# Decoder of two layers: second self attention's output product in three products of split parts, rows split first in the first self attention, feed-forward's raw weights issued by SyncE

**Trace summary.** The page is one execution under the profiler, slowest core; times in us unless marked ns, Lnnn a source line. Parts: engine busy times, 40 slices in busy tenths (PEclk is TensorE's granted clock), DMA queues, the critical chain, the costliest instruction groups (busy, mean ns, idle before and its releaser), DMA issues. The chain is left out here.

```text
span 3372.7 us, 47754 instructions
## 1 busy us (share of the span) xinstructions
PE 2988.1 (89%) x16274; PEld 2015.9 (60%) x16274; DVE 1621.0 (48%) x3128; ACT 1270.7 (38%) x3276; POOL 627.1 (19%) x701
## 2 busy tenths in 40 slices
PE   6999958888883899999979987899999999899998
PEld 4676623333231777777745554788888888544443
DVE  5556556766770321111136665566667666311222
ACT  2434406655562211111125553455565555211111
POOL 1000031223222000000010011333333333110332
PEclk9999979988995999999989998999999999899999
DMA  1000057775653200000010011011121110522342
GB/s 63 25 25 19 13 142 136 143 153 128 147 118 103 84 14 13 14 13 14 7 47 25 25 57 56 32 45 50 60 79 51 51 50 26 191 63 88 105 177 75
DMA packets 129471, 229.71 MB, mean 68 GB/s; under 512 B 17061, under 2 KB 34789, under 8 KB 129296
## 3 DMA queue, kind: packets, MB, share of 16 engines
q1 hardware_dynamic: 98352, 174.73, 18.9%
q0 software_dynamic: 13936, 31.98, 3.2%
q10 hardware_dynamic: 17008, 20.67, 1.9%
HBM read 167.68 MB, written 61.00 MB: 68 GB/s over the span
## 5 line engine op out<-in xcount | busy, mean ns | idle before, releaser
L1407 DVE TENSOR_REDUCE x_minus_max<-banks 128x2 f32<-128x1024 f32 x256 | 308.1, 1222 | 157.6 <-PE banks L1473 155.7
L1355 ACT ACTIVATE x_probs<-banks 128x512 f32<-128x512 f32 x512 | 272.4, 597 | 148.5 <-PE banks L1491 134.5
L580 ACT ACTIVATE a_probs<-banks,a_minus_max 128x128 f32<-128x128 f32 (+1 forms) x512 | 208.4, 430 | 97.0 <-DVE a_minus_max L665 96.4
L1491 PEld LDWEIGHTS banks<-x_stacked_q,x_stacked_k 53*128 53x128 f32 x512 | 64.0, 200 | 208.6 <-issue 156.5
L1491 PE MATMUL banks<-x_stacked_q,x_stacked_k 53*128 53x512 f32 x512 | 160.3, 526 | 28.5 <-ACT x_probs L1355 24.4
L2236 POOL TENSOR_TENSOR x_probs<-x_probs,x_inverse 128x512 f32<-128x512 f32 x128 | 133.1, 1040 | 266.5 <-DVE x_inverse L2442 266.5
L2300 ACT ACTIVATE x_probs<-banks,x_minus_max,x_rroot 128x256 f32<-128x256 f32 x256 | 142.9, 566 | 87.5 <-DVE x_minus_max L2408 87.5
L665 DVE TENSOR_REDUCE a_minus_max<-banks 128x2 f32<-128x512 f32 (+1 forms) x192 | 131.5, 685 | 84.2 <-PE banks L821 71.3
L1473 PE MATMUL banks<-x_stacked_k,x_stacked_q 51*128 51x512 f32 x512 | 135.3, 479 | 40.8 <-DVE x_whole L1424 12.9
L3071 PE MATMUL banks<-m_w,m_xT 128*128 x368 | 167.3, 598 | 3.2 <-issue 3.2
L1823 DVE TENSOR_TENSOR f_hT<-banks,f_silu 128x256 f32<-128x256 f32 (+1 forms) x88 | 37.2, 424 | 268.6 <-ACT f_silu L1736 268.6
(11 more groups left out here) (384 smaller groups left out, 7780.7 us busy)
## 6 DMA issues: line engine op xcount, KB each, us to landing
x_parts_dram<-x_parts SPq DMA_DIRECT2D x16, 1024.0 KB, 6.0
x_x<-x_after SPq DMA_DIRECT2D x24, 512.0 KB, 4.2
x_stacked_k<-x_parts_dram SPq DMA_DIRECT2D x96, 128.0 KB
x_stacked_q<-x_parts_dram SPq DMA_DIRECT2D x96, 128.0 KB
x_after<-a_z SPq DMA_DIRECT2D x16, 512.0 KB, 2.7
x_z<-x_after SPq DMA_DIRECT2D x16, 512.0 KB, 6.6
x_heads_dram<-x_heads_out SPq DMA_DIRECT2D x32, 256.0 KB, 4.7
x_after<-x_z SPq DMA_DIRECT2D x16, 512.0 KB, 3.4
```

Source lines behind the costliest of these rows:

```text
L580: ins = act.activation(probs[:, n % 3, i * width:(i + 1) * width], psum[uses.bank(use)][:, i * width:(i + 1) * width], ACT.Exp, bias=minus ...
L1355: act.activation(probs[:, n % 8, :], psum[at.bank(f"exp{n}")], ACT.Exp, scale=SCALE)\
L1407: dve.tensor_reduce(minus_max[:, c % 2, h % 4:h % 4 + 2, t], at.pair(use), AX.X, ALU.max, negate=True)\
L1491: ins = pe.matmul(psum[at.bank(use)], stacked[1][u][rows, h // 2, s * P:(s + 1) * P].bitcast(F32R), stacked[0][u][rows, h // 2, :].bitcast ...
```

**Old kernel.**

| | before |
|---|---|
| time, median of 3 | 3384.73 us (3370.05 to 3385.86) |
| the profiled execution's own time | 3374.49 us |
| its span | 3372.7 us |
| TensorE busy | 2988.1 us, 89% |
| VectorE busy | 1621.0 us, 48% |
| ScalarE busy | 1270.7 us, 38% |
| mean granted TensorE clock | 0.953 of full |

**Task.**

```python
x = _layernorm(x + _L0_attn_ref(x, L0_attn_q_out, L0_attn_k_out, L0_attn_v_out, L0_attn_w_out), axis=-1)
x = _layernorm(x + _L0_xattn_ref(x, ctx_2048, ...), axis=-1)
x = _layernorm(x + _L0_ffn_ref(x, L0_ffn_W_router, L0_ffn_W_gate, L0_ffn_W_up, L0_ffn_W_down, ...), axis=-1)
x = _layernorm(x + _L1_attn_ref(x, L1_attn_W_dq, ..., L1_attn_W_o), axis=-1)
x = _layernorm(x + _L1_xattn_ref(x, ctx_2048, ...), axis=-1)
x = _layernorm(x + _L1_ffn_ref(x, ...), axis=-1)
...
def _L0_ffn_ref(...):        # 8 experts of rank 8 on top of dense weights, DFF = 1376
    gate = x @ W_gate + _lora(x, sA_gate, sB_gate, scale) + _expert_lora(x, A_gate, B_gate, w, scale)
    up = x @ W_up + _lora(x, sA_up, sB_up, scale) + _expert_lora(x, A_up, B_up, w, scale)
    hidden = jax.nn.silu(gate) * up
    return hidden @ W_down + _lora(hidden, ...) + _expert_lora(hidden, ...)
...
def _L1_attn_ref(...):       # 16 heads of 32, rank 128 in the middle
    cq = _layernorm(x @ W_dq, q_ln_g, q_ln_b)
    Q = cq @ W_uq
    ckv = _layernorm(x @ W_dkv, kv_ln_g, kv_ln_b)
    KV = ckv @ W_ukv
...
    attn = jax.nn.softmax(scores, axis=-1)
    o = jnp.einsum('bhqk,bhkd->bhqd', attn, v)
    o = o.transpose(0, 2, 1, 3).reshape(B, S, D)
    return o @ W_o.T
```

**Modification.** There are three parts. In the second self attention the output product becomes `split_matmul`: 24 products of fp32r parts a sequence in place of 8 float32 ones, with `w_o` rounded by ScalarE and its rest made by VectorE once, and VectorE rounding and subtracting each of the four 128x256 blocks of `ctxT` in every sequence. In the first self attention VectorE rounds only `w_q` and then splits the first rows, ScalarE rounds the other three weights behind its copy of the transposed rows, and VectorE makes all four rests. In the feed-forward the 12 loads of raw weights move from ScalarE's queue to SyncE's, behind the loads of the first two sequences' rows.

```diff
--- before.py
+++ after.py
@@ -259,7 +259,7 @@
     core.nc.sync.dma_start(x_dst[b].rearrange("(j p) d -> p j d", p=P), norm.z[:, u]).then_inc(norm.stored[u], 16)
 
 
-def rows_in_and_out(core, norm, uses, x_src, x_dst, load_context=None, context_free=None):
+def rows_in_and_out(core, norm, uses, x_src, x_dst, load_context=None, context_free=None, behind_first=None):
 
 
     sp = core.nc.sync
@@ -273,6 +273,8 @@
         load_x(core, norm, x_src, u, u)
         if load_context:
             load_context(u, u)
+    if behind_first:
+        behind_first()
     with sp.Fori(0, TURNS - 1) as turn:
         for u in range(2):
             if load_context:
@@ -416,23 +418,23 @@
         probsT = sb("probsT", [P, 2, 4, 3 * P])
         spread = sb("spread", [P, 2, T])
         ctxT = sb("ctxT", [P, 4, T])
-        if not latent:
-            ctx_high = sb("ctx_high", [P, 4, T])
-            ctx_rest = sb("ctx_rest", [P, 4, T])
-            ctx_steps = sem("ctx_steps")
-
-        whole_w = {} if latent else {"q": w_q, "k": w_k, "v": w_v, "o": w_o}
+        ctx_high = sb("ctx_high", [P, 4, T])
+        ctx_rest = sb("ctx_rest", [P, 4, T])
+        ctx_steps = sem("ctx_steps")
+
+        whole_w = {"o": w_o} if latent else {"q": w_q, "k": w_k, "v": w_v, "o": w_o}
         high_w = {key: sb(f"w_{key}_high", [P, KC, D]) for key in whole_w}
         rest_w = {key: sb(f"w_{key}_rest", [P, KC, D]) for key in whole_w}
         loaded = {key: sem(f"w_{key}_loaded") for key in {**whole_w, "o": w_o}}
-        if not latent:
-            rounded = sem("w_rounded")
-            split_by = [sem("w_split_by_dve"), sem("w_split_by_pool")]
-
-        def split_of(key):
-
-            n = "qkvo".index(key)
-            return split_by[n // 2], n % 2 + 1
+        order = list(whole_w)
+        if order:
+            rounded_by_dve = sem("w_rounded_by_dve")
+            rounded_by_act = sem("w_rounded_by_act")
+            w_split = sem("w_split")
+
+        def first_of_all(turn, u):
+
+            return isinstance(turn, int) and turn == 0 and u == 0
         weights_loaded = sem("weights_loaded")
         k_cleared = sem("k_cleared")
         max_ready = sem("max_ready")
@@ -465,10 +467,7 @@
 
         block = ctx.enter_context(nc.Block())
 
-        def split_weight(engine, key):
-
-            engine.wait_ge(rounded, "qkvo".index(key) + 1)
-            subtract(engine, rest_w[key][:, :, :], whole_w[key][:, :, :], high_w[key][:, :, :]).then_inc(split_of(key)[0], 1)
+        by_act = [key for key in order if key != "q"]
 
         @block.sync
         def _(sp):
@@ -484,10 +483,6 @@
                 for j, key in enumerate(("q_b", "kv_b")):
                     pool.dma_start(beta[:, j:j + 1], weights[key].rearrange("(p a) -> p a", a=1)).then_inc(weights_loaded, 16)
             pool.memset(k_of_head[:, :, :], 0.0).then_inc(k_cleared, 1)
-            for key in ("v", "o"):
-                if key in whole_w:
-                    split_weight(pool, key)
-
             def front(turn, u, own):
                 if latent:
                     pool.wait_ge(low_steps, (own * 2 + u) * 4 + 4)
@@ -546,6 +541,10 @@
                 take_xT(turn, u, own)
                 if latent:
                     take_lowT(turn, u, own)
+                if first_of_all(turn, u):
+                    for key in by_act:
+                        act.wait_ge(loaded[key], 16)
+                        high_part_act(act, high_w[key][:, :, :], whole_w[key][:, :, :]).then_inc(rounded_by_act, 1)
 
             def sequence(turn, u, following):
                 b = turn * 2 + u
@@ -607,13 +606,24 @@
 
         @block.vector
         def _(dve):
-            for key in whole_w:
-                dve.wait_ge(loaded[key], 16)
-                high_part(dve, high_w[key][:, :, :], whole_w[key][:, :, :]).then_inc(rounded, 1)
-                if key in ("q", "k"):
-                    split_weight(dve, key)
+            if "q" in whole_w:
+                dve.wait_ge(loaded["q"], 16)
+                high_part(dve, high_w["q"][:, :, :], whole_w["q"][:, :, :]).then_inc(rounded_by_dve, 1)
+
+            def split_weights():
+                for key in order:
+                    if key == "q":
+                        dve.wait_ge(rounded_by_dve, 1)
+                    else:
+                        dve.wait_ge(rounded_by_act, by_act.index(key) + 1)
+                    subtract(dve, rest_w[key][:, :, :], whole_w[key][:, :, :], high_w[key][:, :, :]).then_inc(w_split, 1)
 
             def front(turn, u, own):
+                split_x(turn, u, own)
+                if first_of_all(turn, u):
+                    split_weights()
+
+            def split_x(turn, u, own):
 
                 b = own * 2 + u
                 if not latent:
@@ -694,8 +704,6 @@
                     wait_free(dve, f"R{c}.{u}", turn)
                     dve.tensor_tensor(ctxT[:, c, :], psum[uses.bank(use)][:, 0:T], spread[:, c % 2, :], ALU.mult)\
                         .then_inc(free[uses.bank(use)], 1)
-                    if latent:
-                        return
                     wait_free(dve, use, turn)
                     high_part(dve, ctx_high[:, c, :], ctxT[:, c, :]).then_inc(ctx_steps, 1)
                     dve.wait_ge(ctx_steps, b * 8 + (2 * c + 1))
@@ -729,7 +737,7 @@
 
             def wait_split(key):
 
-                pe.wait_ge(*split_of(key))
+                pe.wait_ge(w_split, order.index(key) + 1)
 
             def transpose_x(turn, u, own):
                 pe.wait_ge(norm.loaded[u], own * 16 + 16)
@@ -875,17 +883,8 @@
                 for t in range(TT):
                     use = f"y{t}.{u}"
                     wait_bank(pe, use, turn)
-                    if latent:
-                        pe.wait_ge(loaded["o"], 16)
-                        if t == 0:
-                            wait_free(pe, f"O3.{u}", turn)
-                    else:
-                        wait_split("o")
+                    wait_split("o")
                     for c in range(4):
-                        if latent:
-                            ins = pe.matmul(psum[uses.bank(use)][:, :], ctxT[:, c, t * P:(t + 1) * P], w_o[:, c, :],
-                                            start=c == 0, stop=c == 3)
-                            continue
                         if t == 0 and c >= 2:
                             pe.wait_ge(ctx_steps, b * 8 + (2 * c + 2))
                         ins = split_matmul(pe, psum[uses.bank(use)][:, :], [part[:, c, t * P:(t + 1) * P] for part in (ctx_high, ctx_rest)],
@@ -1671,7 +1670,13 @@
 
         @block.sync
         def _(sp):
-            rows_in_and_out(core, norm, uses, x_src, x_dst)
+            def load_raw():
+                for k in range(PARTS_OF_W):
+                    for key in ("gate", "up"):
+                        sp.dma_start(raw_part(key, k), weights[key].rearrange("(c p) n -> p c n", p=P)[:, :, columns(k)])\
+                            .then_inc(raw_loaded[k], 16)
+
+            rows_in_and_out(core, norm, uses, x_src, x_dst, behind_first=load_raw)
 
         @block.gpsimd
         def _(pool):
@@ -1696,11 +1701,6 @@
         def _(act):
             act.dma_start(w_first[:, :, :], weights["first"].rearrange("(c p) n -> p c n", p=P)).then_inc(first_loaded, 16)
             act.dma_start(bias[:, :], weights["bias"].rearrange("(a e) -> a e", a=1).broadcast_to([P, E])).then_inc(first_loaded, 16)
-            for k in range(PARTS_OF_W):
-                for key in ("gate", "up"):
-                    act.dma_start(raw_part(key, k), weights[key].rearrange("(c p) n -> p c n", p=P)[:, :, columns(k)])\
-                        .then_inc(raw_loaded[k], 16)
-
             def round_part(k):
 
                 act.wait_ge(raw_loaded[k], 32)
```

**After the run.** New time over old: 0.9962, so close to no change.

| | before | after |
|---|---|---|
| time, median of 20 | 3380.54 us (3364.91 to 3389.64) | 3368.78 us (3352.78 to 3378.59) |
| the profiled execution's own time | 3374.49 us | 3359.78 us |
| its span | 3372.7 us | 3357.9 us |

The ratio is 0.9962, 95% interval 0.995 to 0.9974: 12.8 us faster (0.0038 of 3380.5; interval 8.8 to 16.9 us). Neither profiled execution is a median one: the one before is 6.0 us faster than its kernel's median, the one after 9.0 us.

What follows compares the result with a forecast made beforehand. TensorE waits for other engines at two stage starts and shares the second self attention's loop with VectorE: -14.5 - 12 + 4 = -22.5 us, so 3362 us from 3384.73, with 3345 to 3374 in 8 of 10 cases.

Steps and rivals of the forecast that it cites:

- The first self attention's start: Start of the first self attention: TensorE's first product near 17 us instead of 31.57, 14.5 us less.
- The feed-forward's start: Start of the feed-forward: with SyncE issuing the loads, dense products start near 1092 instead of 1104, 12 us less.
- The second self attention: Output product 1.3 us shorter, loop 1.6 us longer per sequence, weight split 2 us once: about 4 us lost in all.
- The 3.0 us by which the prediction bounded that cost: Second self attention's loop: VectorE's added work costs at most the 3.0 us by which the first self attention's loop was longer.
- The slow case: Full 3.0 us lost in each of eight sequences, nothing gained at the feed-forward's start: 3382 us; within 0.5% had 0.27.
- splitting the output weight: Second self attention: splitting the output weight costs 2 us once.
- A clock that takes back the gain: Experiments' theory 2: granted clock takes back part of the gain in untouched stages, about 8 us; no chance given.
- the 23.6 us expected: Theory 1 for the change without its second self attention part: 14.6 + 9.0 = 23.6 us less, ratio 0.9930.
- "faster": Whole kernel: faster by over 0.5%, chance 0.70.

**Why the prediction was right in its direction and nearly twice the measured size.**

**The main cause.** The kernel became faster by 12.8 us (ratio 0.9962, interval 0.995 to 0.9974) because TensorE's waits at the start of two stages became shorter, and a product that was meant to be cheaper gave some of it back. Tried alone, the new order of the first self attention was 14.2 us faster (ratio 0.9958), SyncE's loads in the feed-forward 5.8 us faster (0.9983), and the split output product in the second self attention 6.4 us slower (1.0019, interval 0.3 to 12.5 us): -13.6 us in all, beside the -12.8 us measured for the whole. Without the split output product the same change is 24 us faster (0.9929). The prediction said 22.5 us less. The changed stages show 22.2 us less in the two profiled executions, and the time doesn't; where the difference goes is in part open (see the sum, below).

**The first self attention's start: right, with half of the reason unsaid.** The prediction said that TensorE waits because VectorE splits the rows behind all weights, and would start near 17 us. It starts at 16.94 us in place of 31.57; the two row operations took 0.69 and 1.23 us and the weight's rest 2.28 us, as the prediction had put them. It did not say why the same subtraction of the rows had taken 5.40 us at this start before. That one and the rounding of the output weight (5.27 us) ran while GpSimd made rests (19.71 to 24.20 and 25.37 to 30.24 us); alone they take 1.23 and 1.22 us. So 8.2 of the 14.6 us are time that these two operations took beyond that; the two other profiled kernels in which GpSimd made rests show the same (5.40 and 5.42 us for the subtraction, 5.52 and 5.45 us for the rounding). The change removes this time in two ways at once, by the order and by leaving GpSimd nothing to subtract, and no run parts the two.

**The feed-forward's start: right in kind, too large.** With SyncE issuing the weights' loads, the prediction put the first dense product 12 us sooner. The first dense product came 10.3 us sooner in its stage (18.9 us behind the rows' load in place of 29.2), and the first sequence ended 9.0 us sooner. Two things were missed. ScalarE could round the first pieces only 15.4 us after the rows' load (1081.71 - 1066.32), where the prediction had 13.5. And TensorE now idles 6.30 us between the low-rank and the dense product, and behind that wait its granted clock is 0.50, which is 1.2 GHz, for the first 3.0 us of dense products (14 of them). Before, the low-rank product led straight into them, and they had the full 2.4 GHz (25 in 3.02 us). The Trainium skill describes this pattern in "TensorE: Matmul & The Clock Gate", section "HAM oscillation — how this bites in real kernels": a wait for data between bursts of products makes the next burst start cold. The trace agrees, with 0.50 against 1.00 of the clock. The stage as a whole was 12.3 us shorter, near the 12 us of the prediction by luck: the other 3.3 us came in later sequences, which the moved loads don't reach (a sequence took 75.8 or 77.4 us in both kernels, the longer time more often before). With SyncE's loads alone the stage gained 9.3 us.

**The second self attention: right, and for the stated reason.** The prediction said 1.3 us less for the output product and 1.6 us more for the loop ahead of it, in every sequence, since VectorE's extra work stands there. At full clock the product went from 6.87 to 5.67 us (-1.20) and the stretch from the first scores to the product from 28.6 to 30.2 us (+1.66). With VectorE's work removed and the 24 products kept the stretch was 28.3 us; with VectorE's work kept and the product float32 it was 30.4 us. So it is the 0.29 and 0.42 us operations on each block, ahead of the copies that TensorE waits for: the wait of the transposes behind VectorE rose from 3.9 to 13.1 us in the stage. The 3.0 us by which the prediction bounded that cost were, as it said, in part a lower clock: in the first self attention, which has this work in both kernels, the loop took 26.8 us at full clock (25.0 here without the low-rank product), and 28.1 us where the clock fell. The slow case that it built on them is also added up wrongly: eight times 3.0 less 1.3 us is 13.6 us and not 10, so 3386 us in place of 3382; it would still have been no change.

**One term that wasn't there.** The prediction counted 2 us once for splitting the output weight at the start of that stage. The rest of the weight was ready at 1720.70, and the key product for VectorE's next copy at about 1721.1: the first scores came 28.1 us behind the rows' load, before 28.8 us. It cost nothing.

**One term that was not foreseen.** In that stage the granted clock falls in places where it does not in the kernel before. Stretches of 1.7 us of the kernel after, around and behind a wait of 1.13 us for VectorE's copy that ends at 1874.99 (length, busy times of PE, PEld, DVE, ACT and POOL, then the granted clock, the share of DMA, GB/s):

```profile
1874.60:1876.30 1.70, 0.92 (x6) 0.62 (x6) 1.58 (x5) 1.52 (x7) 0.00 (x0) 1.00 0.00 0
1876.30:1878.00 1.70, 1.54 (x18) 0.58 (x16) 0.88 (x2) 0.66 (x3) 0.00 (x0) 0.64 0.00 0
1878.00:1879.70 1.70, 1.70 (x12) 1.69 (x9) 1.51 (x4) 0.00 (x0) 0.00 (x0) 0.50 0.00 0
1879.70:1881.40 1.70, 1.53 (x12) 1.29 (x10) 0.99 (x4) 1.23 (x3) 0.00 (x0) 0.86 0.00 0
1881.40:1883.10 1.70, 1.30 (x18) 0.91 (x19) 0.72 (x2) 0.31 (x1) 0.00 (x0) 1.00 0.00 0
```

The clock goes from full to half (1.2 in place of 2.4 GHz) for some 4 us, and the sequence's loop takes 31.5 us in place of 30.2. This happened at 180 and at 270 us of the stage, in the kernel after and in the one with the split product alone, and in the first 300 us of the stage, behind its start, in none of the kernels without VectorE's extra work. With that work and the float32 product it happened once there, at 275 us. So it goes with the waits behind VectorE and not with the split products. The first self attention shows it in the kernel before: two loops of 28.1 us, at 248 and 299 us, have stretches at 0.75 to 0.91 of the clock, while the one that starts at 100.64 and holds a wait of 1.03 us stays at 1.00 throughout. That the waits cause it is likely, but they don't do so every time, and no run shows it by itself. Two such loops (2.6 us) and the 3.7 us that eight sequences of 0.46 us make are 6.3 us, beside the stage's +5.0; but the unchanged stage itself took 383.5 to 388.9 us in four kernels, so one pair of executions proves little here. Over the kernels profiled it averages 389.0 us with the split product and 385.4 us without it.

**The sum.** The prediction's -22.5 us is what the changed stages show in the two profiled executions: -14.9, -12.3 and +5.0, together -22.2 us. That the two agree so closely is in part luck, by the 3.3 us above; averaged over the kernels with and without each part the stages give -14.5, -10.8 and +3.6, together -21.7 us. The whole kernel measured -12.8 us, and the interval (8.8 to 16.9) doesn't reach that sum. In the profiled pair the untouched stages were 7.4 us longer together, the first cross attention 6.2 us. That stage's length is not the change's doing as far as the runs tell: it took 633.0 us before and 631.4, 640.9, 638.4, 645.3, 643.7 and 640.0 us in the six other kernels timed, and in two of them (640.9 and 638.4) it and all that runs ahead of it are as before. With the first self attention's new order it averages 639.9 us over five kernels and without it 637.4 over three, less apart than either group is spread. A clock that takes back the gain was the rival explanation. The change without its second self attention part is 24 us faster (17 to 31), where its two stages show 26.0 us less in the trace. A clock that takes back 8 of the 23.6 us expected would leave 15.6, 1 us outside the interval; one that takes back less is not excluded. What stays open is where at least 5 us of the whole change's stage gains are lost (16.9 at most against 22.2 in the trace). Without VectorE's work on the blocks, but with the 24 products, the kernel was 42 us faster (37 to 48), 29 us more than the whole change, though the stage shows only 16.3 us of it. Both gaps would close if VectorE's work cost more in a usual execution than in the profiled one, but no trace shows that, and timed alone the part cost 6.4 us where its stage shows 6.0.

The time lay in the range, at 3368.78 us for 3345 to 3374, and only 7 us from the 3362 us predicted. That is in part luck: the prediction counted from 3384.73 us, the median of three, and over 20 runs the kernel before took 3380.54 us; counted from there it would have been 11 us off. At 0.38% the change stayed under the 0.5% for which it had given "faster" a chance of 0.70.

**What to carry to other kernels.**

A product of split parts moves work from TensorE to the engine that makes the parts: before splitting, look at what that engine's queue holds at the point, since 0.7 us of VectorE ahead of a copy that TensorE waits for cost more (1.66 us a sequence) than 24 shorter products gained (1.20 us). At a stage's start, order the work by who waits for it: the operand needed first, then the parts of later ones; and let no compute engine that has early work issue a long row of loads. Read each part of a combined change from its own stage, and time the parts one by one; here two gained 24 us together and the third cost 6.4 us when timed alone. And compare an operation's duration at a start with its duration later: where a subtraction takes 5.40 us and then 1.23 us seven times, ask what ran beside it.

**What was not expected of the hardware.**

24 products of 512 columns took 5.67 us, 0.236 us each. By the Trainium skill, "TensorE: Matmul & The Clock Gate", section "Wait — 56ns, not 53.3ns?", back-to-back products of 512 columns start 215.7 ns apart at the full clock, which would be an estimate of 5.18 us; the measured 5.67 us decides.

The first cross attention, unchanged in all eight kernels profiled, lasted 631.4 to 645.3 us at a mean granted clock of 0.84 to 0.86. A stage that varies by 14 us by itself hides a difference of 10 us in one profiled execution.

VectorE's subtraction of 128x1024 took 5.40 us while GpSimd subtracted (4.87 us, from 25.37) and 1.23 us in the seven other sequences; its rounding of 128x2048 took 5.27 us beside GpSimd's other subtraction and 1.22 us without one.
